# One block per cross-attention, one block for the last stage, and query blocks of 56 columns

**Profile.** The page is one execution under the profiler, slowest core; times in us unless marked ns, Lnnn a source line. Parts: engine busy times, 40 slices in busy tenths (PEclk is TensorE's granted clock), DMA queues, the critical chain, the costliest instruction groups (busy, mean ns, idle before and its releaser), DMA issues. The chain is left out here.

```text
span 1003.6 us, 26209 instructions
## 1 busy us (share of the span) xinstructions
PE 794.8 (79%) x9956; PEld 596.2 (59%) x9956; DVE 603.5 (60%) x1207; ACT 537.6 (54%) x729; POOL 24.5 (2%) x30
## 2 busy tenths in 40 slices
PE   2258899999999983675999266999999999999433
PEld 0026677877877872454566224767776777777312
DVE  2354455554555515683354555878888888878576
ACT  1125667667667762442222125777777777777121
POOL 2400000000000000200000000000000000000000
PEclk9978999999999997756899677999999999999855
DMA  3056765775776800001010018656775677572000
GB/s 80 0 136 157 177 170 132 180 186 125 181 187 143 184 14 1 1 1 32 27 45 24 14 61 181 160 124 150 166 175 123 151 170 169 123 167 50 17 6 19
DMA packets 34710, 105.66 MB, mean 105 GB/s; under 512 B 11443, under 2 KB 17584, under 8 KB 34664
## 3 DMA queue, kind: packets, MB, share of 16 engines
q1 hardware_dynamic: 30056, 80.46, 36.6%
q10 hardware_dynamic: 4608, 24.58, 7.8%
HBM read 30.59 MB, written 0.46 MB: 31 GB/s over the span
## 5 line engine op out<-in xcount | busy, mean ns | idle before, releaser
L633 PE MATMUL scores_ps<-qs,ks 128*125 128x256 f32 x1536 | 290.1, 316 | 23.3 <-ACT L_prob L743 11.4
L633 PEld LDWEIGHTS scores_ps<-qs,ks 128*125 128x125 f32 x1536 | 209.0, 189 | 84.8 <-issue 42.0
L743 ACT ACTIVATE L_prob<-scores_ps,L_key_bias 125x896 f32<-125x896 f32 x192 | 188.2, 1010 | 95.4 <-PE scores_ps L633 95.1
L743 ACT ACTIVATE L_prob<-scores_ps 125x896 f32<-125x896 f32 x192 | 173.6, 916 | 75.0 <-PE scores_ps L633 73.4
L883 DVE TENSOR_TENSOR L_prob<-L_prob,L_keep 125x1792 f32<-125x1792 f32 x80 | 160.0, 2018 | 34.3 <-ACT L_prob L743 32.8
L655 PE MATMUL low_ps<-L_prob,v_sb 125*18 125x112 f32 (+1 forms) x6144 | 166.3, 260 | 2.2 <-issue 1.5
L655 PEld LDWEIGHTS low_ps<-L_prob,v_sb 125*18 125x18 f32 (+1 forms) x6144 | 142.3, 99 | 15.4 <-issue 2.0
L573 PE MATMUL low_ps<-wvT_sb,L_ctx_sb 128*125 128x128 f32 x768 | 122.7, 285 | 4.8 <-DVE L_k_low L802 3.8
L567 PE MATMUL low_ps<-L_ctx_sb,wkT_sb 128*128 128x500 f32 x192 | 100.2, 613 | 27.1 <-DMA L_ctx_sb<-ctxT 25.5
L573 PEld LDWEIGHTS low_ps<-wvT_sb,L_ctx_sb 128*125 128x125 f32 x768 | 101.5, 191 | 17.3 <-issue 10.7
L908 DVE COPY v_sb<-low_ps 125x512 f32<-125x512 f32 x48 | 33.1, 691 | 63.5 <-PE low_ps L573 60.7
(11 more groups left out here) (257 smaller groups left out, 732.0 us busy)
## 6 DMA issues: line engine op xcount, KB each, us to landing
ks<-L_k_high SPq DMA_DIRECT2D x256, 187.5 KB, 4.0
L_ctx_sb<-ctxT ACTq DMA_DIRECT2D x32, 750.0 KB, 7.7
ks<-L_k_low SPq DMA_DIRECT2D x128, 187.5 KB, 7.7
moe_w<-w SPq DMA_DIRECT2D x24, 128.0 KB, 2.2
qs<-L_sh_hi SPq DMA_DIRECT2D x32, 3.5 KB, 5.9
qs<-L_sh_lo SPq DMA_DIRECT2D x32, 3.5 KB, 6.0
x_sb<-x SPq DMA_DIRECT2D x1, 448.0 KB, 3.1
out<-x_sb SPq DMA_DIRECT2D x1, 448.0 KB, 2.5
```

Source lines behind the costliest of these rows:

```text
L633: last = nc.tensor.matmul(scores_ps[0:KT, kt % 2, g // 2, GC * (g % 2):GC * (g % 2) + GC], ks[p][:, g, KT * kt:KT * kt + KT], qs[p][:, g, ...
L743: nc.scalar.activation(prob[:, slot_of(p, kt), :, :], scores_ps[0:KT, kt % 2, :, :].rearrange("k a (h c) -> k (a h) c", c=QP)[:, :, 0:S], ...
```

**Old kernel.**

- median of 3 runs: 1006.09 us (1005.68 to 1014.15)
- profiled execution: time, span: 1005.31 us, 1003.6 us
- TensorE busy: 794.8 us (79%)
- VectorE busy: 603.5 us (60%)
- ScalarE busy: 537.6 us (54%)
- GpSimd busy: 24.5 us (2%)
- mean granted clock of TensorE: 0.901
- score matmuls (line 633): 1,536, 290.1 us busy, 23.3 us idle before them
- first and last stretch: 0 to 60 us: TensorE busy 14.4 us
- 950 to 1004 us: TensorE busy 17.6 us, VectorE 35.8 us, clock 0.50

**Reference program.**

```python
x = x + tanh(g_xattn[0]) * cross0(norm(x), ctx, bias)     # stage 1: scores + bias[b, k]
x = x + tanh(g_ffn[0])   * ffn0(norm(x))                  # stage 2: self-attention, then 8 experts, top 2
x = x + tanh(g_xattn[1]) * cross1(norm(x), ctx, mask)     # stage 3: scores masked by mask[q, k]
x = x + tanh(g_ffn[1])   * ffn1(norm(x))                  # stage 4: BitNet linears with GELU

def cross(h, ctx, ...):
    q, k, v = h @ Wq.T, ctx @ Wk.T, ctx @ Wv.T            # cross1 adds bq, bk, bv
    p = softmax(q @ k.T / sqrt(8) + bias)                 # cross1: masked scores are -1e9
    return (p @ v) @ Wo.T                                 # cross1 adds bo

def bitlinear(x, W, b):
    ws = max(mean(|W|), 1e-5);  Wq = clip(round(W / ws), -1, 1) * ws
    xs = max(max_row |x|, 1e-5)
    return (clip(round(x * 127 / xs), -128, 127) * xs / 127) @ Wq.T + b
def ffn1(h): return bitlinear(gelu(bitlinear(h, W1, b1)), W2, b2)
```

**Change tried.**

- `QP` becomes 56, so that a score matmul has 224 columns and a PSUM bank holds eight heads side by side in 448 columns.
- In each cross-attention the preparation of the queries moves into the block of the loop. Its projections are spread between the keys, values and scores of batch 0 over other PSUM banks; parts of it go to ScalarE and GpSimd. The initial block is merged into the first `normalise`. The context of batches 0 and 1 is loaded at the start of the stage.
- The loads of weights that stage 1 doesn't need move from the start of the kernel behind the spread of the keys of batch 1 on SyncE's queue; the bias `bq1` is loaded with them, 12 small transfers.
- The mask is turned in the second stage, on GpSimd in the self-attention and on TensorE and ScalarE before the experts.
- `bitnet` is one block with its normalisation inside; weights are quantised on GpSimd, token tiles go through in groups of 2, 2 and 3, and the second rounding step is folded into the copy from PSUM.

```diff
-QP = 64
+QP = S

-        first = [(x[:, :, :], a["x"]), ..., (w_sb["wqT0"][:, :], a["wqT0"])]
-        loads = [(t[:, :], a[n]) for n, t in w_sb.items() if n != "wqT0"]
+        soon = [(w_sb[n][:, :], a[n]) for n in ("wqT0", "wkT0", "wvT0")]
+        loads = [(t[:, :], a[n]) for n, t in w_sb.items() if n[-1] != "0"]
...
+        loads += [(bq_rep[GD * c:GD * c + GD, g:g + 1], a["bq1"][GD * g:GD * g + GD, :])
+                  for g in range(NG) for c in range(3)]

# cross_attention, before its block: load(act, 0, 0), load(act, 1, 1) at the head of normalise
# SyncE in the block:
                         spread_keys(0, 0)
                         shift_rows(0, 0)
                         exact(0, 0, 0)
                         spread_keys(1, 1)
+                        if not masked:
+                            for dst, src in loads:
+                                sp.dma_start(dst, src).then_inc(weights_in, 16)
+                            sp.wait_ge(weights_in, 16 * len(loads))
# TensorE in the block:
                         for c in range(NKC):
                             keys(0, 0, 0, c)
-                        for c in range(NKC):
-                            pe.wait_ge(kl_done, c + 1)
-                            keys(1, 1, 0, c)
-                        for c in range(2):
-                            pe.wait_ge(kl_done, NKC + c + 1)
+                        pe.wait_ge(rep, 1)
+                        for f in range(4):
+                            fill(f)
+                        for c in range(2):
+                            pe.wait_ge(kl_done, c + 1)
                             for j in range(VC):
                                 values(0, 0, VC * c + j)
-                        pe.wait_ge(kl_done, NKC + 3)
+                        for f in range(4, 10):
+                            fill(f)
+                        pe.wait_ge(kl_done, 3)
                         bound(0)
                         bound_row(0)
+                        exact(0, 0, 0)
...
+                        scores(0, 0, 0, 0)
+                        scores(0, 0, 0, 1)
+                        pe.wait_ge(ex_read, NKT)
+                        for c in range(2):
+                            pe.wait_ge(v_done, c + 1)
+                            keys(1, 1, 0, c)
+                        scores(0, 0, 0, 2)
                         pe.wait_ge(flag_done, 1)
+                        keys(1, 1, 0, 2)
+                        scores(0, 0, 0, 3)
+                        pe.wait_ge(kl_done, NKC + 3)
                         for j in range(VC):
                             values(0, 0, VC * 2 + j)
-                        pe.wait_ge(v_done, 2)
-                        exact(0, 0, 0)
-                        for kt in range(LAG):
-                            scores(0, 0, 0, kt)
# ScalarE in the block: rounds 0..3, values, queries, then the late fills, then
+                        for f in range(LATE, 9):
+                            rounds(f)
+                        absolute(9)
+                        act.wait_ge(parted_late, 4)
...
+                        exps(0, 0, 0)
# GpSimd in the block:
+                        for f in range(LATE, 9):
+                            pool.wait_ge(rounded, f)
+                            pool.wait_ge(parted, f - LATE + 1)
+                            less = q_high[:, f - LATE, :].bitcast(F32)
+                            pool.tensor_scalar(less, less, lo_rows[0:96, :], None, ALU.mult).then_inc(lessened, 1)
+                            pool.wait_ge(lessened, f - LATE + 1)
+                            nc.gpsimd.tensor_tensor(q_parts[:, f - LATE, HALF:2 * HALF], less, q_full[0:96, f, :],
+                                                    ALU.add).then_inc(parted_late, 1)
# exponentials:
-                                prob[:, slot_of(p, kt), :, :],
-                                scores_ps[0:KT, kt % 2, :, :].rearrange("k a (h c) -> k (a h) c", c=QP)[:, :, 0:S],
+                                prob[:, slot_of(p, kt), :, :].rearrange("k (a h) s -> k a (h s)", a=2),
+                                scores_ps[0:KT, kt % 2, :, 0:2 * GC],
# bitnet, VectorE, per group of tiles:
+                groups = ((0, 2), (2, 4), (4, TT))
...
+                            dve.wait_ge(gelu, hi)
+                            nc.vector.tensor_reduce(h_max[:, some], h[:, some, :], AX.X, ALU.max,
+                                                    apply_absolute_value=True).then_inc(hd, 1)
...
+                            for t in range(lo, hi):
+                                dve.wait_ge(hd, at + 5 + (t - lo))
+                                nc.vector.tensor_scalar(h[:, t, :], h[:, t, :], -QB - 1.0, ROUND, ALU.max,
+                                                        ALU.add).then_inc(hq_done, 1)
```

More of the change, by code:

```diff
@@ L144, in program @@
         loads += [(t[:, :], a[n].partition_broadcast(128)) for n, t in rows.items()]
[L145 to L193, removed]
@@ L196, in normalise, with phase @@
+        loads += [(bq_rep[GD * c:GD * c + GD, g:g + 1], a["bq1"][GD * g:GD * g + GD, :])
+                  for g in range(NG) for c in range(3)]
+        x_in, g_in, bias_in, soon_in, weights_in, consts = (
+            sem(n) for n in ("x_in", "g_in", "bias_in", "soon_in", "weights_in", "consts"))
+        spaces, halfway, ext_red, ks_ones = (sem(n) for n in ("spaces", "halfway", "ext_red", "ks_ones"))
         def normalise(tag, src, dst):
-            def phase(affine=None, transposed=True):
+            def phase(affine=None, transposed=True, first=None, last=None):
+                first, last = first or {}, last or {}
@@ L207, in phase, with _ @@
                     with nc.Block() as block:
+                        if "sp" in first:
+                            @block.sync
+                            def _(sp):
+                                first["sp"](sp)
+                        if "pool" in first:
+                            @block.gpsimd
+                            def _(pool):
+                                first["pool"](pool)
                         @block.vector
                         def _(dve):
+                            if "dve" in first:
+                                first["dve"](dve)
                             for t in range(TT):
@@ L231, in _ @@
                                                         ALU.subtract, ALU.mult).then_inc(normed, 1)
+                            if "dve" in last:
+                                last["dve"](dve)
                         @block.scalar
                         def _(act):
+                            if "act" in first:
+                                first["act"](act)
                             act.wait_ge(dv, 2 * TT + 1)
@@ L250, in _ @@
                             def _(pe):
+                                if "pe" in first:
+                                    first["pe"](pe)
                                 for t in range(TT):
@@ L504, in after, with load, fill_bank @@
                     return t * 2 + (u + k), (u + k) % 2, t + (u + k) // 2
+                def load(act, n, p):
+                    act.dma_start(ctx_sb[:, p, :], a["ctxT"][bass.ds(n, 1), :, :].rearrange("a c k -> (a c) k")
+                                  ).then_inc(ctx_in[p], 16)
+                fills = [(g, 0) for g in range(NG)] + [(None, 0)] + [(g, 1) for g in range(NG)] + [(None, 1)]
+                LATE = 5
+                def fill_bank(f):
+                    return out_bank if f == 9 else scores_ps[:, f % 4 // 2, f % 2, :]
@@ L661, in products, with fill @@
                                 last.then_inc(pv_done, 1)
+                        def fill(f):
+                            g, hf = fills[f]
+                            if f in (4, 5, 6, 7, 8):
+                                pe.wait_ge(scaled, f - 3)
+                            w = wq_rep[:, g, :, :].rearrange("p c d -> p (c d)") if g is not None else wqT[:, :]
+                            nc.tensor.matmul(fill_bank(f)[0:rows_of(f), 0:HALF], w, hT[:, HALF * hf:HALF * hf + HALF],
+                                             start=True, stop=True).then_inc(filled, 1)
@@ L757, in queries @@
                                     ACT.Identity, scale=blk[0:96, i:i + 1]).then_inc(qs_done, 1)
-                        load(0, 0)
-                        load(1, 1)
-                        for n in range(2):
-                            for c in range(NKC):
-                                high(n, n, c)
-                            if masked and n == 0:
-                                queries(0, 0, range(HG))
-                        for c in range(NVC if masked else 0):
-                            values(0, 0, c)
@@ L768, in _, with rounds @@
-                        for kt in range(LAG):
-                            exps(0, 0, kt)
+                        def rounds(f):
+                            if f >= LATE and not masked:
+                                act.wait_ge(scaled_late, f - LATE + 1)
```

(141 more changed lines are left out.)

580 lines of the change are left out of this document (288 added, 292 removed).

**Effect.** The edit saved 6.9% of the run time.

| | before | after |
|---|---|---|
| median | 1006.48 us (1005.68 to 1014.15) | 937.65 us (935.99 to 945.36) |
| profiled execution: time, span | 1005.31 us, 1003.6 us | 938.36 us, 936.5 us |

The ratio is 0.9315, with a 95% interval of 0.9247 to 0.9384: 6.8% faster. The forecast was 936 us.

What follows compares the result with a forecast made beforehand. The prediction took TensorE to bound the cross-attention loops, and small dependent VectorE operations and engine handovers the last stage. Sum: 1006 - 18 - 14 - 23 - 13 - 4 + 2 = 936 us, range 905 to 968.

Steps and rivals of the forecast that it cites:

- Preparation of stage 1: First cross-attention up to its loop: first exponential at about 47 us, batch 1's scores near 77 instead of 91; gain 14 us.
- a new wait: Stage 1: SyncE issues 33 weight loads at 0.47 us each, 15 us, before the shift rows of batch 1.
- three barriers and the wait for the context: Ahead of the first scores in both cross-attentions, at 79.3 and 618.9 us before: these waits are now skipped.
- Preparation of stage 3: Second cross-attention up to its loop: no weight loads in the way, mask work moved to stage 2; gain 23 us.
- Query blocks of 56 columns: Cross-attention loops, bound by TensorE: 1,536 narrower score matmuls save 22 us, of which 18 are counted.
- with 224 columns each should take 14 ns less: Score matmuls of the cross-attention loops: 14 ns saved on each, from 115 ns per 256-column block; 22 us over 1,536.
- The allowance of 4 us for ScalarE's exponentials: Cross-attention loops: only 18 of 22 us counted, as ScalarE's exponentials sometimes end the wait.
- The danger that the prediction named: Score matmuls at 224 columns fall to the two-pass rate, 376 ns each, about 1355 us; slower by over 1%: chance 0.07.
- Last stage: Token tiles in groups need near 3 us each instead of 5.0, gaining 13 us; preparation loses about 4 us of time.
- Mask work in stage 2: Second stage takes over the mask work of the third and pays 2 us for it.

**Why the prediction was right, and where its terms missed.**

The forecast was 936 us, and the change took 937.65. The main cause of the gain, 67.1 us in the profiled executions: the cross-attentions got from their start to the end of batch 0 in 39.7 us less (14.6 in stage 1, 25.1 in stage 3), and the last stage took 15.3 us less; the loops behind batch 0 gave 13 us. In the cross-attentions single runs show GpSimd's fills out of VectorE's way (12.1 us), the mask turned a stage earlier (9.6 us) and the context loaded at the start of the stage (2.0 and 3.8 us), with 13.1 us lost again to the weight loads in front of batch 1; the remaining 25 us go with the merged blocks.

**Preparation of stage 1, forecast 14 us with a new wait in it: right in size, by a cause that was only partly seen.** The trace has 14.6. The prediction put the first exponential at 47 us, it came at 44.5, and it foresaw that the 33 weight loads on SyncE would delay batch 1: TensorE waited 16.5 us for the shift rows. The loads held the queue for 18.3 us, not 15, and their landing for another 1.5. Its two absolute times were off, batch 1's first scores at 81.1 instead of 77 us, and before at 97.9 instead of 91; the difference of the two was 16.8 us, not 14. Timeline of the kernel before:

```profile
97.93 1.20 PE L633 MATMUL scores_ps<-qs,ks 128*125 128x256 f32 x8
```

In the changed kernel, moving the loads ahead of the keys of batch 1 alone gave 15 us (922.69 us). The prediction put the gain down to three barriers and the wait for the context; a large part of it is something else. In the kernel before, GpSimd's fills of the key, query and value tiles stood beside VectorE's preparation, and they cost 12.1 us: with the semaphore wait behind them taken out and the mask turned in stage 2, batch 0 of stage 1 ended as late as before (104.03 us), and with the fills then moved to the start of the kernel it ended at 91.97 us. The change takes them away in two ways: VectorE fills v_sb and the query tiles, and GpSimd fills only 32 partitions of the keys, beside VectorE operations that it doesn't hold. That the forecast of this term still came out is in part luck.

**Preparation of stage 3, forecast 23 us: right, 25.1.** Turning the mask in stage 2 alone, with all blocks as before, gave 9.6 us of it. With the context loaded late again batch 0 ended 3.8 us later. That leaves 11.7 us for the merged block with its overlap of projections, keys and values, as a remainder and not as a run of its own. The same remainder in stage 1 is 13.6 us (14.6 got, 13.1 given back to the loads at the end of batch 0, less 12.1 for the fills and 2.0 for the early context). Both remainders, 25 us together, take the single effects as if they simply added up; that the merged blocks are their cause is argued and not shown.

**Query blocks of 56 columns, forecast 18 us, measured 10 to 13: the direction was right, the size was not.** The step that failed is "with 224 columns each should take 14 ns less", which takes the moved columns to set the pace all the way down. Four matmuls went from 0.46 to 0.43 us, 7.5 ns each. In the kernel before, the block alone gave 10 us (996.56 us), and the two loops behind batch 0 took 13.0 us less in the changed kernel. With only 168 columns moved a batch lost only another 0.13 us, and four loads stood 0.43 us apart at either width: at 224 columns the 125-column weight load of each matmul has taken over. The allowance of 4 us for ScalarE's exponentials was made for a cause that isn't the main one. The danger that the prediction named, that at 224 columns a score matmul would fall to the slower rate of the key matmul (376 ns each), didn't come.

**Last stage, forecast 13 us for taking the token tiles in groups and 4 for the preparation: right, 12.3 and 3.0.** The first product with the quantised weights comes 15.4 us behind the first statistics instead of 18.4, and from there to the end it is 27.6 instead of 39.9 us. With the old last stage alone put back, the stage took 16.0 us more. Timeline of VectorE after: the largest value is taken over two or three tiles at once, three times, 5.3 and 5.5 us apart, and not seven times, 5.0 us apart:

```profile
912.21 1.22 DVE L1751 TENSOR_REDUCE bit_h_max<-bit_h 128x2 f32<-128x1024 f32 x1
...
917.51 1.21 DVE L1751 TENSOR_REDUCE bit_h_max<-bit_h 128x2 f32<-128x1024 f32 x1
...
923.01 1.75 DVE L1751 TENSOR_REDUCE bit_h_max<-bit_h 128x3 f32<-128x1536 f32 x1
```

**Mask work in stage 2, forecast 2 us, measured 0.9.** It runs on GpSimd and in gaps of the other engines.

The errors cancel in part: 5 us too much for the columns and 2 for the last stage, against 3 too little for the preparations and 1 too much for stage 2. That the sum was better than its terms is luck. The ledger also rests on one profiled execution of each kernel, and those differ by some us in when the clock returns.

**What to carry to other kernels.**

Follow each preparation to the first instruction of the steady loop, and ask at every block what stands in front of it in the same queue: here 33 small loads in front of two rows of 3.5 KB held TensorE for 16.5 us, and another order in the queue made the kernel 15 us faster. Before counting columns saved on a matmul, count its weight load; when the two are near each other, the narrower stream pays only down to the load. And a fill that nobody waits for can still hold another engine: look for an instruction whose own duration is absurd for its size.

**What the runs showed of the hardware.**

- A VectorE tensor_scalar of 16 f32 elements, SBUF to SBUF, took 14.31 us beside GpSimd's fills and 0.16 us without them. It was held through five fills in a row, until the last had ended, and not only through the one that ran when it came. Two tensor_tensor of the same stretch ran in 0.36 and 0.16 us beside the first fill. The Trainium skill (SBUF — State Buffer, Who interferes with whom) says that VectorE's tensor_scalar can go into a mode that takes the port pair which GpSimd uses, that whoever is first has it for the whole instruction, and that tensor_tensor contends only with a GpSimd operation that reads SBUF. The trace agrees on which operations are held; here the hold lasted over all the fills that stood in GpSimd's queue.
- The same kind of operation was not held where its input was PSUM: in the changed kernel two tensor_scalar of 96x448 from the score banks took 1.34 us together at 22.96 us, beside GpSimd's fills of 16.33 to 26.46 us.
- In the last stage of the changed kernel GpSimd's tensor_scalar of 128x512 takes 2.03 us, and the seven row scalings of VectorE beside it took 2.36 us, where the same seven take 1.88 us in stage 3. The row scalings lie in the chain of work that ended last, so up to 0.5 us of the last stage may be this; no run takes it apart.
- Score matmuls behind loads of 125 columns at 2.4 GHz stood 115 ns apart with 256 columns (four in 0.46 us) and 107 ns with 224 and with 168 (four in 0.43 us). Value matmuls, which move 128 columns behind loads of the same size, stood 110 ns apart (four in 0.44 us).
